# Grouped convolution on sixteen 32 x 32 pieces of the TensorE array, with the first stage's steps in a new order

**Profiler page.** How to read it: one execution, slowest core, us unless ns; L and a number is a source line. 1 busy time by engine, 2 the same in 40 slices (tenths; PEclk the granted TensorE clock), 3 DMA queues, 4 the chain that set the end, 5 groups by cost and what they waited for, 6 DMA issues and landing times.

```text
span 741.4 us, 12710 instructions
## 1 busy us (share of the span) xinstructions
PE 515.7 (70%) x4393; PEld 396.4 (53%) x4393; DVE 384.8 (52%) x1043; ACT 343.8 (46%) x736; POOL 350.9 (47%) x352
## 2 busy tenths in 40 slices
PE   5999831117375754268999998655888978987960
PEld 2455630012144544136777776245887977977860
DVE  4446678899311102389999998782211212111127
ACT  1112136627221111137787765204756756756655
POOL 2000000000478877276888884006676776766640
PEclk9999955557696777558999997856998998989995
DMA  9800246000154553700000001552111111111218
GB/s 319 332 22 21 57 95 166 0 0 0 36 146 101 112 132 33 234 5 1 4 3 3 3 3 45 128 142 72 40 47 43 44 47 40 47 44 44 47 59 313
DMA packets 40765, 56.13 MB, mean 76 GB/s; under 512 B 10464, under 2 KB 30880, under 8 KB 40320
## 3 DMA queue, kind: packets, MB, share of 16 engines
q1 hardware_dynamic: 29584, 40.64, 17.3%
q0 software_dynamic: 10688, 14.04, 8.2%
q10 hardware_dynamic: 432, 0.66, 0.3%
HBM read 35.42 MB, written 19.89 MB: 75 GB/s over the span
## 4 chain that ended last, share of the span: by engine, by line
PE 33%; POOL 18%; issue 14%; DVE 13%; ACT 9%; DMA 6%; another core or an unknown queue 5%; SPq 0%; ACTq 0%; DVEq 0%; POOLq 0%
PE psum L1401 9%; PE psum L1685 6%; POOL arena L566 5%; PE psum L1691 5%; PE psum L1701 4%; PE psum L1385 4%; POOL scratch L510 3%; ACT arena_b L1214 2%; DMA y_odd<-arena,idx_w 2%; POOL y_even L520 2%; POOL v_x L556 2%; POOL x_tok L549 2%; ACT arena_b L1212 2%; POOL x_tok L573 1%
## 5 line engine op out<-in xcount | busy, mean ns | idle before, releaser
L1134 DVE TENSOR_TENSOR arena<-arena,psum 128x384 f32<-128x384 f32 x71 | 39.4, 554 | 172.1 <-remote 72.4
L510 POOL DMA_INDIRECT scratch<-table,idx x32 | 33.7, 1054 | 195.8 <-DVE idx L853 186.3
L588 POOL DMA_INDIRECT arena<-normed,gather_i x71 | 73.7, 1038 | 63.3 <-DVE gather_i L1110 42.0
L596 POOL DMA_INDIRECT results<-arena,dest_i x71 | 72.7, 1024 | 49.2 <-ACT arena L1354 35.0
L1685 PE MATMUL psum<-arena,arena_b 128*128 128x128 f32 x426 | 70.3, 297 | 13.3 <-issue 9.7
L566 POOL TENSOR_TENSOR arena<-arena,peak 128x1024 f32<-128x1024 f32 x32 | 60.9, 1904 | 26.1 <-DVE peak L965 26.1
L1691 PE MATMUL psum<-arena,arena_b 128*128 128x128 f32 x426 | 66.1, 292 | 6.7 <-issue 6.6
L1332 ACT COPY arena_b<-w_sb 128x768 f32 x71 | 59.6, 839 | 23.4 <-issue 22.3
L1685 PEld LDWEIGHTS psum<-arena,arena_b 128*128 128x128 f32 x426 | 59.2, 206 | 18.7 <-issue 13.6
L1701 PE MATMUL psum<-arena 128*128 128x128 f32 x426 | 66.4, 293 | 3.6 <-issue 3.4
L1401 PE MATMUL psum<-scratch,conv_sb 128*128 128x512 f32 x144 | 66.3, 608 | 0.8 <-ACT scratch L1178 0.8
(11 more groups left out here) (251 smaller groups left out, 1085.7 us busy)
## 6 DMA issues: line engine op xcount, KB each, us to landing
arena<-in_w_down_dram SPq DMA_DIRECT2D x8, 768.0 KB
w_sb<-in_w_dram SPq DMA_DIRECT2D x3, 1536.0 KB, 15.0
y_odd<-zeros SPq DMA_DIRECT2D x4, 512.0 KB
table<-xn SPq DMA_DIRECT2D x8, 256.0 KB, 2.3
y_even<-x_tok SPq DMA_DIRECT2D x16, 128.0 KB
normed<-extra SPq DMA_DIRECT2D x8, 256.0 KB, 2.3
x_image<-x_tok SPq DMA_DIRECT2D x16, 128.0 KB
x_tok<-x_image SPq DMA_DIRECT2D x1, 2048.0 KB
```

Source lines behind the costliest of these rows:

```text
L510: nc.gpsimd.indirect_dma_start(out=rows_b[:, e // 4 % 4, e % 4, :], out_offset=None, in_=table[:, :], in_offset=bass.IndirectOffsetOnAxis( ...
L588: nc.gpsimd.indirect_dma_start(out=rows_d[:, t % ROWS_D, :], out_offset=None, in_=normed[:, :], in_offset=bass.IndirectOffsetOnAxis(ap=gat ...
L596: nc.gpsimd.indirect_dma_start(out=results[:, :], out_offset=bass.IndirectOffsetOnAxis(ap=dest_i[:, t:t + 1], axis=0), in_=yx_d[:, t % OUT ...
L1134: nc.vector.tensor_tensor(act_d[:, b, :], silu_d[:, b, :], psum[:, 4 + b, 0:FF_D], ALU.mult).then_inc(e_act, 1)
```

**Old kernel.**

| | us |
|---|---|
| median of 3 runs (743.15 to 745.31) | 743.51 |
| the profiled execution | 743.21 |
| its span, first to last instruction | 741.4 |
| TensorE busy in the span | 515.7 (70%) |
| VectorE busy | 384.8 (52%) |
| GpSimd busy | 350.9 (47%) |
| ScalarE busy | 343.8 (46%) |
| mean granted TensorE clock | 0.811 of full |

**Computes.**

```
x = x + relu(conv3x3(ln(x), kernel, groups=8) + bias)     # eps 1e-6, SAME padding
t = tokens of x
h = ln(t) @ W_router + b_router                            # eps 1e-5
Sm = softmax(h)
G, idx = top_k(Sm.T, 128)                                  # each of 32 experts takes 128 tokens
t = t + sum over experts of G * (silu(t[idx] @ W_up + b_up) @ W_down + b_down)
x = x + shifted window attention(ln(x))                    # 16 heads, windows of 8 x 8
t = t + mixture of 8 experts, two for each token(ln(t))
```

**Patch.** The weights of a tap are cut down from 128 x 128 to 128 x 32: row group `q` of 32 input channels holds the two convolution groups that give output channels 32 `q` to 32 `q` + 31. A matmul now takes 32 rows of the image and 32 columns of weights, and lands in 32 partitions of PSUM bank `q`: four taps side by side in the four column groups of the array, and the four row groups `q` in four banks. The 36 pieces of a block go as taps 0 to 3, 4 to 7 and 8, so each bank then holds, in its four quadrants of partitions, four partial sums over taps. ScalarE copies the four banks into `partial` (`partial_sums`), and `add_taps` adds the four quadrants with a 128 x 32 matrix of ones and zeros (`fold`), one matmul for each `q`, into one bank, from which the relu reads.

That takes banks 0 to 3; the rest of the stage has one bank for each purpose. So `transpose_a` and `transpose_b` share a bank and wait for each other, `transpose_back` has one bank, and the logits have one: VectorE must add the bias of the first half (`first_logits`) before `route` may go on with the fifth block. `norm_b` moves from VectorE to ScalarE, as `x * rstd + (-mean * rstd)` with the second term from VectorE (`scale_b`). The lists of all three engines are new, `transpose_a` stands behind the convolution of the block before, and the second norm of block n comes in round n + 5.

Two buffers move because `conv_sb` is smaller, and two semaphore arrays become one. The cut diff:

```diff
-FIRST_TAPS = 5
+QUARTER = P // 4
+BANK_SUM, BANK_ROWS, BANK_BACK, BANK_LOGITS = 4, 5, 6, 7
...
+    parts["fold"] = p[:, None] % QUARTER == np.arange(QUARTER)[None, :]
...
-        conv_sb = sb("conv_sb", [P, TAPS, P])
+        conv_sb = sb("conv_sb", [P, TAPS, QUARTER])
+        partial, _ = shared(arena, 0, [P, 2, 4, 512])
...
-            def norm_b(n):
-                if n > 0:
-                    dve.wait_ge(b_tr, n)
-                    dve.wait_ge(b_tab, 16 * n)
-                block_norm(n, 1, b_sqrt, b_xn)
-
-            short_pipeline(BLOCKS, [(variance_a, 0), (norm_a, 0), (norm_b, 4), (residual, 3), (variance_b, 3)])
+            def scale_b(n):
+                tiles = slice(4 * n, 4 * n + 4)
+                inverse_root(tiles, b_sqrt, n + 1)
+                nc.vector.scalar_tensor_tensor(recentre[:, tiles], mean[:, tiles], -1.0, rstd[:, tiles], ALU.mult,
+                                               ALU.mult).then_inc(b_rs, 1)
...
+            def first_logits(n):
+                if n == BLOCKS // 2 - 1:
+                    dve.wait_ge(ld_w, 16 * len(LOADS))
+                    add_bias_b(0).then_inc(b_first, 1)
+
+            variance_a(0)
+            short_pipeline(BLOCKS, [(first_logits, 7), (norm_a, 0), (residual, 4), (variance_b, 4), (next_variance, 0),
+                                    (scale_b, 4)])
...
-            short_pipeline(BLOCKS, [(lambda n: block_root(n, a_var, a_sqrt), 0), (pad, 0), (relu, 2),
-                                    (lambda n: block_root(n, b_var, b_sqrt), 4), (evac_b, 5)])
+            def partial_sums(n):
+
+                if n > 1:
+                    act.wait_ge(a_sum, n - 1)
+                for q in range(4):
+                    act.wait_ge(a_conv, 4 * n + q + 1)
+                    nc.scalar.copy(partial[:, n % 2, q, :], psum[:, q, :]).then_inc(a_part, 1)
+
+            def norm_b(n):
+                act.wait_ge(b_rs, n + 1)
+                if n > 0:
+                    act.wait_ge(b_tr, n)
+                    act.wait_ge(b_tab, 16 * n)
+                for t in range(4 * n, 4 * n + 4):
+                    ins = nc.scalar.activation(xn[:, 1, t % 4, :], x_tok[:, t, :], ACT.Identity, bias=recentre[:, t:t + 1],
+                                               scale=rstd[:, t:t + 1])
+                ins.then_inc(b_xn, 1)
+
+            short_pipeline(BLOCKS, [(lambda n: block_root(n, a_var, a_sqrt), 0), (evac_b, 6), (norm_b, 5), (pad, 0),
+                                    (partial_sums, 1), (lambda n: block_root(n, b_var, b_sqrt), 4), (relu, 2)])
...
                 pe.wait_ge(a_pad, n + 1)
-                if n > 1:
-                    pe.wait_ge(a_relu, n - 1)
-                taps(n, range(FIRST_TAPS))
-                if n + 1 < BLOCKS:
-                    transpose_a(n + 1)
-                taps(n, range(FIRST_TAPS, TAPS)).then_inc(a_conv, 1)
+                for first in range(0, TAPS, 4):
+                    for tap in range(first, min(first + 4, TAPS)):
+                        dy, dx = tap // 3, tap % 3
+                        out = slice(QUARTER * (tap - first), QUARTER * (tap - first + 1))
+                        for q in range(4):
+                            rows = slice(QUARTER * q, QUARTER * (q + 1))
+                            if n > 0 and tap == 0:
+                                pe.wait_ge(a_part, 4 * (n - 1) + q + 1)
+                            ins = nc.tensor.matmul(psum[out, q, :], conv_sb[rows, tap, :],
+                                                   xpad[rows, 2 * n:2 * n + 2, dy:dy + SIDE, dx:dx + SIDE],
+                                                   start=first == 0, stop=tap + 4 >= TAPS, skip_group_check=True)
+                            if tap == TAPS - 1:
+                                ins.then_inc(a_conv, 1)
+
+            def add_taps(n):
+
+                pe.wait_ge(a_part, 4 * n + 4)
+                if n > 0:
+                    pe.wait_ge(a_relu, n)
+                for q in range(4):
+                    ins = nc.tensor.matmul(psum[QUARTER * q:QUARTER * (q + 1), BANK_SUM, :], C("fold"), partial[:, n % 2, q, :],
+                                           start=True, stop=True, skip_group_check=True)
+                ins.then_inc(a_sum, 1)
...
+                if n >= BLOCKS // 2:
+                    pe.wait_ge(b_first, 1)
...
-            transpose_a(0)
-            short_pipeline(BLOCKS, [(transpose_b, 4), (convolve, 0), (transpose_back, 1), (route, 5)])
+            short_pipeline(BLOCKS, [(convolve, 1), (transpose_a, 0), (add_taps, 2), (transpose_back, 3), (transpose_b, 5),
+                                    (route, 6)])
```

More of the change, by code:

```diff
@@ L368, in metaformer @@
         a_res = sem("a_res")
+        a_part = sem("a_part")
+        a_sum = sem("a_sum")
+        b_rs = sem("b_rs")
+        b_first = sem("b_first")
         b_xn, b_tr, b_xt, b_logit = (sem(f"b_{s}") for s in ("xn", "tr", "xt", "logit"))
@@ L385, in metaformer @@
         done = sem("done")
-        c_ld = [sem(f"c_ld{i}") for i in range(4)]
         (c_sum, c_rel, c_one, c_xn, c_tr, c_xt, c_qkv, c_q, c_k, c_v, c_s, c_sb, c_mx, c_sub, c_exp, c_pt,
@@ L537, in _ @@
                 first, end = CHUNKS_C[c]
[L538 removed]
+                pool.wait_ge(ld_x[c], 16 * 3)
                 pool.wait_ge(c_sum, c)
@@ L696, in col_half, with add_bias_b @@
                 return ap.rearrange("p (g j) -> p g j", j=4)[:, :, 2 * h:2 * h + 2]
-            def minus_top(h):
[L699 to L704, removed]
+            def add_bias_b(h):
+                dve.wait_ge(b_logit, (h + 1) * BLOCKS // 2)
+                return nc.vector.tensor_tensor(of_half(gate[:], h),
+                                               psum[:, BANK_LOGITS, :].rearrange("p (j g e) -> p g j e", j=2, e=EXPERTS_B),
+                                               br_sb[:].unsqueeze(1).unsqueeze(1).to_broadcast([P, 8, 2, EXPERTS_B]),
+                                               ALU.add)
+            def first_logits(n):
[5 more added lines that the diff above has]
+                                    (scale_b, 4)])
+            def minus_top(h):
+                if h > 0:
+                    add_bias_b(h).then_inc(dve_seq, 1)
+                    dve.wait_ge(dve_seq, dve_n.next())
+                else:
+                    dve.wait_ge(b_first, 1)
                 nc.vector.tensor_reduce(col_half(top[:], h), of_half(gate[:], h), AX.X, ALU.max).then_inc(dve_seq, 1)
@@ L1193, in evac_b @@
                     act.wait_ge(b_logit, n - 1)
[L1194 to L1197 removed]
+                nc.scalar.copy(xt[:, n % 2, :], psum[:, BANK_ROWS, :]).then_inc(b_xt, 1)
+            def partial_sums(n):
[15 more added lines that the diff above has]
+                                    (partial_sums, 1), (lambda n: block_root(n, b_var, b_sqrt), 4), (relu, 2)])
             gate_v = gate[:].rearrange("p (g j) e -> p g j e", j=4)
@@ L1393, in transpose_a @@
                     pe.wait_ge(a_pad, n)
+                if n > 5:
+                    pe.wait_ge(b_xt, n - 5)
                 for k in range(4):
-                    ins = transpose(psum[:, 0, P * k:P * (k + 1)], xn[:, 0, k, :])
+                    ins = transpose(psum[:, BANK_ROWS, P * k:P * (k + 1)], xn[:, 0, k, :])
                 ins.then_inc(a_tr, 1)
-            def taps(n, which):
-                for tap in which:
-                    dy, dx = tap // 3, tap % 3
-                    ins = nc.tensor.matmul(psum[:, 2 + n % 2, :], conv_sb[:, tap, :],
-                                           xpad[:, 2 * n:2 * n + 2, dy:dy + SIDE, dx:dx + SIDE],
-                                           start=tap == 0, stop=tap == TAPS - 1)
-                return ins
             def convolve(n):
@@ L1726, in lay_out @@
     width = k.shape[2]
-    conv = np.zeros((P, TAPS, P), k.dtype)
-    for g in range(P // width):
-        s = slice(g * width, (g + 1) * width)
-        conv[s, :, s] = k.reshape(TAPS, width, P)[:, :, s].transpose(1, 0, 2)
+    conv = np.zeros((P, TAPS, QUARTER), k.dtype)
+    for co in range(P):
+        i = co // width * width
+        conv[i:i + width, :, co % QUARTER] = k[:, :, :, co].reshape(TAPS, width).T
     up = a["L0_ffn_W_up"]
```

36 lines of the change are left out of this document (19 added, 17 removed).

**Estimate beforehand.** TensorE's convolution and transposes were taken to bound the first stage. Convolutions 22.1 us less and tail 4.8 more made 17.3 us less than the profiled 743.21, so 726 us, range 718 to 733 (0.61).

**Effect.** Faster: a run takes 2.6% less time than it did.

The changed kernel takes **724.54 us** (median of 8 runs, 722.2 to 725.75) against 743.33 for the kernel before in the same session (8 runs, 740.58 to 745.31): ratio 0.9739, 95% interval [0.9719, 0.9759]. The profiled execution took 723.38 us with a span of 721.6, that is 19.8 us less than before in both.

What follows compares the result with a forecast made beforehand.

Steps and rivals of the forecast that it cites:

- The convolution: First stage, TensorE: 36 small pieces replace 18 passes per block, 2.95 us (2.6 to 3.15) instead of 7.73.
- eight at once: Rival for the convolution: only eight pieces run together, 4.4 us a block, 738 us in all; chance 0.14.
- pieces of one row group in line: Rival for the convolution: pieces sharing a row group run one after another, 8.7 us a block, about 790 us; chance 0.04.
- The loop through the copies: First stage: convolution 2.95, transposes 0.69, pad 0.49 and four copies 2.06 stand in series, 6.2 us a block.
- the rival: First stage: copies and convolution overlap, so ScalarE alone sets the pace, 5.3 us a block, 720 us; chance 0.07.
- The step that missed: First stage: the 6.2 us loop sets all seven rounds, with TensorE's own 6.3 us a block (router included) just fitting.
- The clock: First rounds: one fall to 1.2 GHz while TensorE has gaps, reckoned at 3.5 us and put in at 3.
- First convolution and seven rounds with the fall: First stage up to the last convolution's end: 5.0 + 7 x 6.2 + 3 = 51.4 us, against 73.5 before.
- The tail: From the last convolution's end to the gate's transposes: 26.0 us against 21.25, second norms 4.1 us apart.
- The second norm on ScalarE: First stage: four activations, about 1.68 us, ahead of the pad; hidden, with 0.2 us to spare.
- The gate: End of the first stage: the gate's transposes should begin near 87.3 us instead of 104.65.
- Behind it: Everything after the gate's transposes: same times as before; a change of more than 2 us would show the forecast wrong.

Runs made afterwards that it cites:

- e2: Changed kernel with two taps side by side instead of four, five groups of pieces: 738.6 us, ratio 0.9892 to the kernel before.
- e10: Changed kernel with all nine taps of one row group before the next row group: 748.31 us, ratio 1.0071 to the kernel before.
- e5: Changed kernel with its pieces ordered row group by row group, clock low until about 80 us in its profiled execution: 764.74 and 844.5 us.
- e3: Changed kernel with each of the four banks copied a second time into an unread buffer: 747.31 us, ratio 1.0001 to the kernel before.
- e9: Changed kernel with copies of 256 instead of 512 columns from the third block on, result not usable: 722.48 us, ratio 0.9709 to the kernel before.
- e4: Changed kernel with the second norm back on VectorE: 728.01 us, ratio 0.9734 to the kernel before.
- e7: Changed kernel with two buffers for the second norm and a semaphore for each table write in flight: 722.3 us, ratio 0.9698 to the kernel before.

**Why the prediction was right, and where its steps missed.**

Predicted 726.0 us, measured 724.54. By its steps, with the profiled execution:

- *The convolution*, taken at 2.95 us (2.6 to 3.15), is **3.14** where it waits for nothing, at the upper end. Both rivals on the array fail: eight at once was put at 4.4 (e2, which has eight at once, takes 4.43 to 4.51), pieces of one row group in line 8.7. The Trainium skill has it in "TensorE: Matmul & The Clock Gate", What overlaps and what doesn't, that a weight load overlaps running matmuls only where the row group differs. Four pieces of each row group, at different columns, within 3.14 us do not agree with that. The same section of the Trainium skill has matmuls start and end strictly in the order of the program. The runs agree that order matters (3.14 us in the changed kernel, 5.56 in e10), but in e5, as read above, a later row group's first piece began 0.86 us ahead of an earlier one's ninth tap.
- *The loop through the copies*, predicted at 6.2, is **5.99**, term by term: 2.82 for 2.95, 0.62 for 0.69, 0.49 and 2.06 as put in. The prediction had convolution and copies not overlap at all; 0.32 of the convolution's 3.14 us do, as its pieces begin bank by bank while the last copies run. e3 and e9 show that it is the copies. The Trainium skill's rule in "TensorEngine Tiling (Array Packing)", PSUM Bottleneck, that emptying PSUM may become the bottleneck, holds in four rounds of 5.99, in series with the pieces and not, as the rival had it, beside them.
- *The step that missed* is the one behind it: the loop was to hold all seven rounds, while TensorE's 6.3 "just fits" under it. It holds five, one of them with the fall of the clock. In the last two **TensorE's own 6.55 holds**, and 6.3 was already more than 6.2 when I wrote it. The rounds ahead of the second norm's steps leave less room, too: TensorE's own work there is 5.31 us (e9), not 4.6 to 5.1, so the loop holds them by 0.68 and not by 1.1 to 1.6. I had also looked for the copies in the chain of waits. They are not there, because the chain steps from a piece to the piece before it on TensorE; the wait shows as a convolution of 3.82 instead of 3.14.
- *The clock*: one fall came, where one was put in. It cost **1.5 us, not 3**, and it does not come in each execution: that it came in this one is luck.
- *First convolution and seven rounds with the fall*, put at 5.0 + 46.4 = 51.4, took 59.96 - 10.07 = **49.9**.
- *The tail*, put at 26.0, took 86.41 - 59.96 = **26.45**. The last norms stand 4.01 us apart, put in at 4.1. But ScalarE does the last block's copies, a relu and an evacuation between the norm at 57.56 and the next at 62.77, 5.2 us instead of 4.1; I had taken the table write as the only thing in between.
- *The second norm on ScalarE* costs nothing that can be told, as put in; what it saves VectorE in the later rounds it loses in the tail (e4).
- *The gate* was forecast near 87.3 and began at 86.41. *Behind it*, the same times were forecast; the profiled execution was 1.6 us shorter there, by the clock's fall that lay elsewhere, which is luck again.

So the size comes out right partly because misses of both signs are small: 1.5 less in the rounds and the fall, 0.45 more in the tail, and 1.6 less behind the gate in the execution that was profiled. Together they make 19.8 us of gain instead of 17.3.

**What to carry to other kernels.**

Pieces of the array can take less than half the time of whole-array matmuls that are mostly zeros (3.14 us against 7.73 here), but what they leave in PSUM must be emptied, and where the next matmuls write into the same banks, that copy stands in series with them: add up the loop, not the engines. Then add up each engine as well, round by round, since the longer of the two sums holds. And where one and the same group of instructions is sometimes longer at an unchanged clock, the surplus is a wait, even if the chain of waits shows no other engine.

**What the runs showed of the hardware that was not expected.**

- The order of pieces in the program decides which run together: 3.14 us against 5.56 for the same 36 pieces (changed kernel, e10).
- One program's clock does not fall in the same places in each execution. In the first stage the changed kernel fell to the lower level once for 3.4 us (18.3 to 21.7) or not at all, and the stretch from the gate's transposes to the end of the span, the same instructions each time, took 635.2 us in one execution of it (721.6 - 86.41), 635.9 in the other (720.5 - 84.62) and 638.5 in e7 (723.8 - 85.28). A gain of 2 us in one stage is seen in that stage, not in one execution's total.
- The copies that e3 adds, and the longer waits of TensorE that they bring, came with more time at the lower level: some 13 us in the first stage of e3, 3.4 or none in the changed kernel. Row group by row group, TensorE counted as busy for 25.35 of 26.60 us and stayed at the lower level until 36.6 us (e10).
